# Unrolling the batch loop, PSUM banks of its own for the expert part, and k's projection at the head of a slot

## The chip, the cores and the metric

One NeuronCore of a Trainium2 chip runs the kernel. The metric is the device time of one execution in microseconds; a program of this kind is timed several times and the median is given. The profile is of one execution. TensorE (PE) does the matmuls, VectorE (DVE), ScalarE (ACT) and GpSimd (POOL) the rest, and the queue of SyncE (SP) issues most of the transfers. The engines run their own instruction streams in order and meet at semaphores.

## What is computed

The input x has 8 batches of 1024 rows of 256 values. Each batch goes through linear attention with 16 heads of 32, a decay mask on half of the heads and key smearing, then through a capacity-limited expert part that works on the 127 rows with the highest router weight:

```python
mod = (_silu(L0_c) @ L0_wmod).reshape(L0_c.shape[0], 6, 1, -1)
h = _layernorm(x) * (1 + ca) + sa
x = x + ga * attn(h)      # q, k: softmax over 32; smear; tril(q k^T * mask); normalise; v; silu(p) * o @ W_out; ln
h = _layernorm(x) * (1 + cb) + sb
x = x + gb * ffn(h)
# ffn: weights = h @ router_w + router_b; top 127 of 1024; gather; rmsnorm; rope; 16-head attention of 127 x 127
#      with the gathered mask; wo; rmsnorm; gelu(w1); w2; times the row's weight; scatter back
```

## The kernel before

A batch is cut into 8 tiles of 128 rows. The program of each engine is written out by hand as a sequence of slots, `slot_work(b, i, ...)`, one for each tile, so a batch has slots 0 to 7. In the slot of tile t an engine does the attention of tile t, the tail (output product, layernorm, second modulation) of tile t-1, the projections of q and k for tile t+1, the transposes of z for tile t+2 and the first layernorm of tile t+3. Batch 0 and batch 7 are written out; batches 1 to 6 are one hardware loop, `Fori(1, B - 1)`, on each of the five engines.

The expert part of batch b-1 runs inside the slots of batch b. It is cut into parts (`wbc`, `thr`, `place`, `index`, `hnT`, `qkv`, ..., `gT`, `w2`), and `hook(h)` at place h = 4i + 0..3 of slot i runs the parts that a table gives to that place: `wbc` at 4 (slot 1), `thr` at 8 (slot 2), `place` at 9, `index` at 10, `hnT` at 16 (slot 4), `qkv` at 17, `gT` at 28 and `w2` at 29 (slot 7). Batch 0 has no expert work in its slots; after batch 7 the parts run one after the other.

PSUM has eight banks of 128 x 512 float32, `ps[:, bank, :]`. Bank 0 takes q's projection, bank 1 k's projection and, in its first half, the output product y; bank 2 the transposed q and bank 3 the smeared keys, and both the scores; bank 4 v's projection, the sums and z's transposes; bank 5 p's projection, the denominators and the transposed gate. Banks 6 and 7 take the expert part's products. In the kernel before, bank 6 also takes two products of the attention: the natural-order keys (transposes at L866, copied out to `k_nat` by ScalarE at L1214) and U (L895, copied to `Uc` at L1224). So each of these waits until the last reader of the expert part's last product in bank 6 is done, which `settle(b, h)` finds by going back over the hooks; and each hook at place 2 or 3 of a slot waits for `u_ready`.

The order of TensorE in a slot: transposes of q (L846), smeared keys (L825, L832), k's projection of the next tile (L747, L749, L750, bias L757), bias and projection of v and p, hook, first half of the scores (L812), natural-order keys (L866), q's projection of the next tile, z's transposes (L740), denominators (L797), second half of the scores, hook, output product of the tile before (L804), U (L895), state (L902), gate transposes (L789), hook, sums (L912), hook. "The head of a slot" is the first of these.

VectorE in a slot: the maxima of the next tile's k (L1450, n = 1), a first layernorm statistic, k minus its maximum (L1458, `k_shifted`), cumulative key sums (the scans at L1483), hook, gate (L1507), probabilities (L1588, `probs_a`), k's sum (L1468), the maxima of q (L1450, n = 0) and q's shift (L1462, `q_shifted`), k's scaling, reciprocal of the denominators (L1493), second probabilities (L1604), hook, then the tail with y's last reader L1521 (`y_used`), and the gated output L1500 (`ogT_ready`), whose source are the sums. GpSimd multiplies `qz` (L587), which the denominators need, and the gate by the reciprocals (L593). ScalarE copies the transposed q (L1200) and the smeared keys (L1204) out of PSUM, makes `ksd` (L1189) from them, and makes z of tile t+3 (L1164, L1168) at a slot's end.

In the loop the values that semaphores are compared with depend on the batch, so they are computed in registers; `counted` keeps such a count for the semaphores that an engine uses against itself. The wait ahead of k's projection is

```python
pe.wait_ge(zT_ready, t + 1)
after(pe, k_shifted, t)
after(pe, y_used, t - 2)
```

where t is here the tile projected, the next one.

## Time and profile before

| | us |
|---|---|
| median of 3 runs | 1783.15 |
| lowest, highest | 1774.02, 1784.79 |
| profiled execution | 1780.96 |
| its span | 1779.2 |
| TensorE busy | 1491.5 (84%) |
| VectorE busy | 1293.0 (73%) |
| GpSimd busy | 778.8 (44%) |
| ScalarE busy | 688.6 (39%) |
| batch 0, slots 0 to 7 (80.2 to 228.8) | 148.6 |
| one batch of the loop (839.3 to 1044.3) | 205.0 |
| TensorE's mean granted clock, share of full | 0.862 |

The span is what the profile covers; the execution is 1.8 us longer. Busy time is the union of an engine's instructions. A wait stands in the profile at the instruction that waited, with the engine and line that released it; "issue" stands where the profile shows no releaser. The granted clock of TensorE has two levels, 1.2 GHz (0.5) and 2.4 GHz (1.0); a stretch's number is its mean.

### The profile page before, as it was taken

The numbers are of one execution on the slowest core, as the hardware profiler recorded it, in microseconds if no ns is written. First come the engines' busy times: TensorE is split into PE (matmuls) and PEld (weight loads), VectorE is DVE, ScalarE is ACT, GpSimd is POOL, SyncE is SP. The second block draws the span as 40 slices with busy tenths as digits, with TensorE's granted clock in tenths as the row PEclk, the third lists the DMA queues.
The fourth block names the chain that finished last, engine by engine and source line by source line (L and its number), as shares of the span: only waits on it lengthen the run. The fifth ranks groups of instructions, "written<-read, shape, count | busy, mean of one in ns | idle before, by whom it ended". The sixth has DMA issues, their size and how long they took to land.

```text
span 1779.2 us, 45220 instructions
## 1 busy us (share of the span) xinstructions
PE 1491.5 (84%) x17176; PEld 1016.2 (57%) x17176; DVE 1293.0 (73%) x3389; ACT 688.6 (39%) x1311; POOL 778.8 (44%) x1125
## 2 busy tenths in 40 slices
PE   3399997898889998898889988899878998899245
PEld 1166665575557665676566665576555765566233
DVE  6579898776887679766977678876787768875421
ACT  2443453434534444343524434353534344342221
POOL 3445545534463354534554344633455244632300
PEclk8689998898888898789978898798989899898656
DMA  6000110100110010100111001100101001100000
GB/s 194 27 8 26 32 44 16 43 14 20 40 33 23 16 47 8 40 22 17 46 14 40 16 20 37 37 25 11 47 16 43 11 22 40 32 13 10 25 15 3
DMA packets 66449, 53.17 MB, mean 30 GB/s; under 512 B 32816, under 2 KB 60096, under 8 KB 66240
## 3 DMA queue, kind: packets, MB, share of 16 engines
q1 hardware_dynamic: 40992, 43.76, 7.7%
q0 software_dynamic: 25248, 6.49, 2.3%
q8 instruction: 147, 2.41, 0.6%
q14 instruction: 62, 0.51, 0.1%
HBM read 32.12 MB, written 17.87 MB: 28 GB/s over the span
## 4 chain that ended last, share of the span: by engine, by line
PE 39%; DVE 21%; issue 17%; POOL 11%; ACT 9%; DMA 1%; SPq 1%; POOLq 0%; DVEq 0%; ACTq 0%
PE ps L804 5%; PE ps L812 4%; PE ps L747 3%; PE ps L749 3%; PE ps L750 2%; PE ps L797 2%; POOL rs L550 2%; PE ps L1038 2%; PE ps L825 2%; DVE qkt L1483 2%; PE ps L1050 2%; DVE big L1648 2%; PE ps L1015 2%; PE ps L866 1%; DVE stage L1604 1%
## 5 line engine op out<-in xcount | busy, mean ns | idle before, releaser
L550 POOL TENSOR_TENSOR rs<-ve,nhalf 128x1 f32<-128x1 f32 x192 | 125.3, 653 | 373.2 <-DVE ve L1418 373.0
L747 PE MATMUL ps<-Whl,zT 128*128 128x512 f16 x512 | 206.6, 403 | 7.2 <-ACT zT L1158 7.0
L593 POOL TENSOR_TENSOR gate<-gate,rec 128x512 f32<-128x512 f32 x64 | 67.3, 1052 | 327.0 <-DVE rec L1493 326.8
L749 PE MATMUL ps<-Whl,zT 128*128 128x512 f16 x512 | 205.2, 401 | 0.0
L750 PE MATMUL ps<-Whl,zT 128*128 128x512 f16 x512 | 203.9, 398 | 0.0
L1450 DVE TENSOR_REDUCE qk_max<-ps 128x16 f32<-128x512 f32 x128 | 87.7, 685 | 148.4 <-PE ps L757 143.4
L804 PE MATMUL ps<-Wo_s,ogT 128*128 128x256 f32 x512 | 167.2, 484 | 4.0 <-DVE ogT L1500 4.0
L812 PE MATMUL ps<-qkt 32*128 32x128 f32 x2048 | 165.7, 302 | 0.1
L812 PEld LDWEIGHTS ps<-qkt 32*128 32x128 f32 x2048 | 139.4, 203 | 15.4 <-issue 12.4
L1174 ACT ACTIVATE qk_e<-qk_e,w_max 128x512 f32<-128x512 f32 x128 | 92.1, 719 | 127.4 <-DVE qk_e L1458 82.2
L804 PEld LDWEIGHTS ps<-Wo_s,ogT 128*128 128x128 f32 x512 | 120.6, 244 | 30.6 <-issue 6.9
L1164 ACT ACTIVATE z<-hbuf,z_shift,rs 128x256 f32<-128x256 f32 x64 | 38.4, 600 | 208.3 <-POOL z_shift L558 208.3
L866 PE MATMUL ps<-ident,qkt 128*128 128x128 f32 x256 | 49.5, 324 | 62.4 <-DVE GE L1662 29.2
L797 PE MATMUL ps<-blocks,qkt 128*128 128x4 f32 x512 | 72.5, 265 | 28.1 <-POOL qkt L587 22.4
L750 PEld LDWEIGHTS ps<-Whl,zT 128*128 128x128 f16 x512 | 52.5, 102 | 67.4 <-issue 12.0
L747 PEld LDWEIGHTS ps<-Whl,zT 128*128 128x128 f16 x512 | 52.0, 101 | 67.3 <-issue 30.7
L1224 ACT ACTIVATE Uc<-ps 128x128 f32<-128x128 f32 x64 | 17.3, 270 | 188.3 <-PE ps L895 188.2
L797 PEld LDWEIGHTS ps<-blocks,qkt 128*128 128x128 f32 x512 | 69.4, 211 | 32.6 <-POOL qkt L587 25.1
L587 POOL TENSOR_TENSOR qkt<-qkt 128x512 f32<-128x512 f32 x64 | 83.3, 1302 | 0.0
L1604 DVE TENSOR_TENSOR stage<-ps,mask 128x1024 f32<-128x1024 f32 x64 | 74.8, 1169 | 11.3 <-PE ps L812 11.3
L1588 DVE TENSOR_TENSOR stage<-ps,mask 128x1024 f32<-128x1024 f32 x64 | 77.7, 1214 | 4.7 <-PE ps L812 4.7
L564 POOL TENSOR_TENSOR zhl<-z,zhl 128x256 f16<-128x256 f32 x64 | 44.6, 697 | 78.5 <-ACT zhl L1168 78.5
(325 smaller groups left out, 3623.1 us busy)
## 6 DMA issues: line engine op xcount, KB each, us to landing
xt<-in_L_attn_x_dram SPq DMA_DIRECT2D x64, 128.0 KB, 2.5
out_dram<-ob SPq DMA_DIRECT2D x64, 128.0 KB, 1.7
x_rows<-x SPq DMA_DIRECT2D x64, 128.0 KB, 2.3
mod_b<-mod_rows SPq DMA_DIRECT2D x8, 640.0 KB, 4.0
mod_f<-mod_rows SPq DMA_DIRECT2D x8, 384.0 KB, 4.7
Wf<-in_L_ffn_w_dram SPq DMA_DIRECT2D x2, 1024.0 KB, 8.8
mod_a<-mod_rows SPq DMA_DIRECT2D x8, 256.0 KB, 3.5
big<-in_L_wmod_dram SPq DMA_DIRECT2D x1, 1536.0 KB
```

The costliest lines, as they stand in the source:

```text
L550: pool.tensor_tensor(dst, src, nhalf[0:dst.shape[0], :], ALU.pow).then_inc(done, 1)
L587: pool.tensor_tensor(qz, zcum, qT, ALU.mult).then_inc(qz_ready, 1)
L747: pe.matmul(ps[:, bank, :], zT[:, i % 2, 0, c, :], Whl[:, 0, c, nn], start=(first and c == 0), stop=False)
L749: pe.matmul(ps[:, bank, :], zT[:, i % 2, 0, c, :], Whl[:, 1, c, nn], start=False, stop=False)
L750: mm = pe.matmul(ps[:, bank, :], zT[:, i % 2, 1, c, :], Whl[:, 0, c, nn], start=False, stop=(not first and c == DC - 1))
L797: mm = pe.matmul(ps[:, 5, 4 * g:4 * (g + 1)], qz[:, g, :], blocks[:], start=True, stop=True)
L804: mm = pe.matmul(ps[:, 1, 0:D], ogT[:, c, :], Wo_s[:, c, :], start=(c == 0), stop=(c == EC - 1))
L812: mm = pe.matmul(ps[:, 2 + r % 2, g * P:(g + 1) * P], ksT[q, g, :], qT[q, g, :], start=True, stop=True)
L1174: act.activation(rows, rows, ACT.Exp, scale=w_max[:, n:n + 1]).then_inc((q_exp, k_exp)[n], 1)
L1450: step(dve.tensor_reduce(qk_max[:, n, :], ps[:, n, :].rearrange("p (h d) -> p h d", d=HD), AX, ALU.max))
L1588: dve.tensor_tensor(probs[:, 0:2].rearrange("p r g i -> p r (g i)"), ps[:, 2:4, :], mask[:, 0:2].rearrange("p r g i -> p r (g i)"), ALU.mu ...
L1604: dve.tensor_tensor(probs[:, 2:4].rearrange("p r g i -> p r (g i)"), ps[:, 2:4, :], mask[:, 2:4].rearrange("p r g i -> p r (g i)"), ALU.mu ...
```

## The change

It has three parts.

1. The hardware loop over batches 1 to 6 is written out on all five engines. The register values become constants.
2. Banks 6 and 7 are the expert part's alone. The natural-order keys go to bank 1, behind k's shift of the next tile, and U goes to bank 0, behind q's shift of the next tile. `settle`, its table and the hooks' waits for `u_ready` are gone. `wbc` waits for `w2_used` of the expert batch before. q's projection waits until U of the tile before has been copied out.
3. k's projection of the next tile, with its bias, becomes the first work of a slot on TensorE.

The numbers of engine instructions in a batch and their shapes stay; nothing is moved on the other engines.

```diff
-    at = {"n": 0, "batch": None, "first": 0, "per": 0, "start": 0}
...
+    at = {"n": 0}
...
     def sync():
-        eng.wait_ge(sem, value())
+        eng.wait_ge(sem, at["n"])
...
             def project_q(t, i):
                 pe.wait_ge(zT_ready, t + 1)
                 after(pe, q_shifted, t)
+                after(pe, u_ready, t - 1)
...
-            def output(t, keys):
+            def output(t):
                 pe.wait_ge(ogT_ready, t + 1)
-                pe.wait_ge(k_shifted, keys)
...
+                if more:
+                    project_k(t + 1, i + 1)
+                    bias_k()
                 pe.wait_ge(k_scaled, t + 1)
                 pe.wait_ge(q_exp, t + 1)
                 after(pe, probs_b, t)
...
                 smeared_keys(i).then_inc(kT_psum, 1)
-                if more:
-                    project_k(t + 1, i + 1)
-                    bias_k()
                 bias_v_p(t)
...
-                if i > 0:
-                    if not first:
-                        settle(b - 1, 4 * i)
-                elif not first:
-                    pe.wait_ge(s["w2_used"], b)
-                after(pe, u_ready, t)
+                pe.wait_ge(k_shifted, t + 2 if more else t + 1)
                 for g in range(G):
-                    mm = pe.transpose(ps[:, 6, g * P:(g + 1) * P], ksT[:, g, :], ident[:])
+                    mm = pe.transpose(ps[:, 1, g * P:(g + 1) * P], ksT[:, g, :], ident[:])
...
                 if tail:
-                    output(t - 1, t + 2 if more else t + 1)
-                if not first:
-                    settle(b - 1, 4 * i + 1)
+                    output(t - 1)
...
-                pe.wait_ge(k_nat_ready, t + 1)
+                pe.wait_ge(q_shifted, t + 2 if more else t + 1)
...
-                        mm = pe.matmul(ps[q, 6, g * HD:(g + 1) * HD], k_nat[:, g, q], val, start=True, stop=True)
+                        mm = pe.matmul(ps[q, 0, g * HD:(g + 1) * HD], k_nat[:, g, q], val, start=True, stop=True)
...
                 if part == "wbc":
+                    pe.wait_ge(s["w2_used"], b + 1)
                     pe.wait_ge(s["wf_ready"], b + 1)
...
                 def hook(h):
-                    if h % 4 > 1:
-
-                        pe.wait_ge(u_ready, b * NT + h // 4 + 1)
...
-            with pe.Fori(1, B - 1) as b:
+            for b in range(1, B - 1):
                 batch(b, False, False)
             batch(B - 1, False, True)
-            pe.wait_ge(s["w2_used"], B)
-            output(B * NT - 1, B * NT)
+            output(B * NT - 1)
```

TensorE's stream at the start of slot 2 of a batch, before (L846 q's transposes, L825 and L832 the keys, L747 to L757 the projection of k and the bias rows):

```order
L912 MATMUL ps<-stage,v 32x128 x15
L846 MATMUL ps<-ident,qk_e 128x128 [waits q_exp,probs_b,k_scaled,u_ready]
L846 MATMUL ps<-ident,qk_e 128x128 x3
L825 MATMUL ps<-stage,qk_e 32x128 x16
L832 MATMUL ps<-smear_e,qk_e 32x1 x16
L747 MATMUL ps<-Whl,zT 128x512 [waits y_used,k_shifted,zT_ready]
```

And of the change (L726 to L736 the projection and bias, L828 q's transposes, L804 and L811 the keys):

```order
L884 MATMUL ps<-stage,v 32x128 x15
L726 MATMUL ps<-Whl,zT 128x512 [waits y_used,k_shifted,zT_ready]
L728 MATMUL ps<-Whl,zT 128x512
L729 MATMUL ps<-Whl,zT 128x512
L736 MATMUL ps<-bias,ones_bf 128x512
L828 MATMUL ps<-ident,qk_e 128x128 [waits probs_b,q_exp,k_scaled]
L804 MATMUL ps<-stage,qk_e 32x128 x16
L811 MATMUL ps<-smear_e,qk_e 32x1 x16
L736 MATMUL ps<-bias,ones_bf 128x512 [waits ogT_ready]
```

The projection with its waits for `y_used` and `k_shifted` now stands ahead of q's transposes and the keys, and directly ahead of the bias row that waits for ogT stand the keys.

TensorE's stream around the natural-order keys in the same slot, before (L927 is the part `thr`, L866 the keys' transposes, L797 the denominators):

```order
L927 MATMUL ps<-ident,thr 128x128 [waits rmin_ready]
L812 MATMUL ps<-qkt 128x128 [waits qT_ready,ks_ready]
L866 MATMUL ps<-ident,qkt 128x128 [waits u_ready,ge_ready]
L866 MATMUL ps<-ident,qkt 128x128 x3
L747 MATMUL ps<-Whl,zT 128x512 [waits q_shifted,zT_ready]
L797 MATMUL ps<-blocks,qkt 128x4 [waits gate_ready,qz_ready]
```

And of the change (L900 `thr`, L840 the keys' transposes, L777 the denominators):

```order
L900 MATMUL ps<-ident,thr 128x128 [waits rmin_ready]
L791 MATMUL ps<-qkt 128x128 [waits qT_ready,ks_ready]
L840 MATMUL ps<-ident,qkt 128x128 [waits k_shifted]
L840 MATMUL ps<-ident,qkt 128x128 x3
L726 MATMUL ps<-Whl,zT 128x512 [waits u_ready,q_shifted,zT_ready]
L777 MATMUL ps<-blocks,qkt 128x4 [waits gate_ready,qz_ready]
```

The order is the same; the wait for ge_ready, a reader of the expert part's bank, is replaced by the wait for k_shifted.

The end of the loop on TensorE, before:

```order
L912 MATMUL ps<-stage,v 32x128 x15
L1096 REGISTER_ALU [waits u_ready]
L1096 COMPARE_AND_BRANCH
L846 MATMUL ps<-ident,qk_e 128x128 [waits probs_b,q_exp,k_scaled]
```

After the change the rows L1096 stand nowhere; the sums of slot 7 are followed by the projection of k of the next batch's slot 0, as in the second piece.

## Rows read from the trace of the kernel before

**Rows 1.** Page, part 1: busy us (share of the span), instructions.
```profile
PE 1491.5 (84%) x17176; PEld 1016.2 (57%) x17176; DVE 1293.0 (73%) x3389; ACT 688.6 (39%) x1311; POOL 778.8 (44%) x1125
```
**Rows 2.** Page, costliest groups: count, busy and mean, idle before with releasers.
```profile
L866 PE MATMUL ps<-ident,qkt 128*128 128x128 f32 x256 | 49.5, 324 | 62.4 <-DVE GE L1662 29.2 <-ACT hnT L1238 15.5 <-ACT qkfT L1238 8.8
```
**Rows 3.** Windows: slots 2, 4, 7; stretch, length, busy by engine, clock, DMA.
```profile
core 0: us, PE busy (x) PEld busy (x) DVE busy (x) ACT busy (x) POOL busy (x), PEclk, DMA share, GB/s
...
875.70:906.10 30.40, 23.40 (x278) 15.40 (x274) 27.11 (x82) 9.19 (x19) 11.00 (x17) 0.83 0.04 11
...
930.60:960.20 29.60, 26.24 (x282) 17.23 (x279) 25.45 (x73) 11.60 (x20) 12.00 (x19) 0.83 0.13 43
...
1018.40:1044.30 25.90, 21.30 (x278) 15.24 (x277) 15.49 (x41) 11.18 (x17) 11.58 (x14) 1.00 0.07 16
```
**Rows 4.** Waits, 839.3 to 1044.4: us in total, times, longest.
```profile
PE ps L866 <- DVE GE L1662: 4.2, 1, 4.2
...
PE ps L797 <- POOL qkt L587: 3.3, 1, 3.3
...
PE ps L866 <- ACT hnT L1238: 2.2, 1, 2.2
...
PE ps L866 <- ACT qkfT L1238: 1.5, 1, 1.5
...
PE ps L866 <- ACT mrowT L1238: 1.0, 1, 1.0
```
**Rows 5.** Waits, whole span.
```profile
DVE qk_max L1450 <- PE ps L757: 143.4, 67, 6.1
...
PE ps L846 <- issue: 16.0, 5, 3.5
```
**Rows 6.** Windows at the loop's edge: three with a jump, the last without.
```profile
631.60:651.60 20.00, 17.05 (x191) 10.87 (x189) 14.78 (x37) 7.48 (x14) 10.98 (x18) 0.91 0.12 30
...
1246.00:1268.60 22.60, 18.84 (x188) 12.16 (x188) 14.73 (x37) 7.40 (x14) 10.90 (x17) 0.85 0.11 26
423.90:448.20 24.30, 20.14 (x189) 13.17 (x189) 15.36 (x41) 7.37 (x14) 10.82 (x17) 0.79 0.10 25
...
1450.60:1469.80 19.20, 17.63 (x192) 11.26 (x188) 14.92 (x37) 7.03 (x14) 10.82 (x18) 0.91 0.12 29
```
**Rows 7.** Timeline of slot 2: start, length, instruction, idle before with releaser.
```profile
877.18 0.47 DVE L1521 SCALAR_TENSOR_TENSOR t<-ps,mv,mod_b 128x256 f32<-128x256 f32 x1
...
880.48 0.39 PE L757 MATMUL ps<-bias,ones_bf 32*128 32x512 bf16 x2 [0.91 <-DVE ogT L1500]
...
886.17 0.69 DVE L1458 TENSOR_TENSOR qk_e<-ps,qk_max 128x512 f32<-128x512 f32 x1
...
890.85 1.11 PE L866 MATMUL ps<-ident,qkt 128*128 128x128 f32 x4 [4.17 <-DVE GE L1662]
...
892.44 0.67 DVE L1468 TENSOR_REDUCE k_sum<-qk_e 128x16 f32<-128x512 f32 x1
...
894.87 0.69 DVE L1450 TENSOR_REDUCE qk_max<-ps 128x16 f32<-128x512 f32 x1 [1.76 <-PE ps L757]
```
**Rows 8.** Timeline of slot 7: qz and the denominators.
```profile
822.58 1.27 POOL L587 TENSOR_TENSOR qkt<-qkt 128x512 f32<-128x512 f32 x1
...
825.87 1.01 PE L797 MATMUL ps<-blocks,qkt 128*128 128x4 f32 x8
```
**Rows 9.** Timeline of slot 4: the denominators.
```profile
945.25 1.84 PE L797 MATMUL ps<-blocks,qkt 128*128 128x4 f32 x8 [0.91 <-DVE gate L1507]
```
**Rows 10.** Timeline of a plain slot, batch 0, slot 6.
```profile
194.32 0.66 PE L846 MATMUL ps<-ident,qk_e 128*128 128x128 f32 x4
...
196.28 0.39 PE L747 MATMUL ps<-Whl,zT 128*128 128x512 f16 x1
...
198.10 0.69 DVE L1450 TENSOR_REDUCE qk_max<-ps 128x16 f32<-128x512 f32 x1 [1.15 <-PE ps L757]
...
198.46 0.59 ACT L1204 ACTIVATE qkt<-ps 128x512 f32<-128x512 f32 x1
```

More of the change, by code:

```diff
@@ L27, in counted @@
 def counted(eng, sem):
-    at = {"n": 0, "batch": None, "first": 0, "per": 0, "start": 0}
-    def value():
-        if at["batch"] is None:
-            return at["n"]
-        return (at["batch"] - at["first"]) * at["per"] + at["n"]
+    at = {"n": 0}
     def step(ins):
@@ L47, in link @@
         sync()
-    return link, step, sync, at
-def enter_loop(at, batch, first, per):
-    at["batch"], at["first"], at["per"], at["start"] = batch, first, per, at["n"]
-def leave_loop(at, batches):
-    steps = at["n"] - at["start"]
-    assert steps == at["per"], f"{steps} steps in a batch, {at['per']} stated"
-    at["n"] = at["start"] + steps * batches
-    at["batch"] = None
+    return link, step, sync
 def fourth(b, i):
@@ L465, in _ @@
             batch(0, True, False)
-            with sp.Fori(1, B - 1) as b:
+            for b in range(1, B - 1):
                 batch(b, False, False)
@@ L689, in _ @@
             batch(0, True, False)
-            with pool.Fori(1, B - 1) as b:
-                enter_loop(at, b, 1, POOL_LINKS)
+            for b in range(1, B - 1):
                 batch(b, False, False)
-            leave_loop(at, B - 2)
             batch(B - 1, False, True)
@@ L1095, in _ @@
             batch(0, True, False)
-            with pe.Fori(1, B - 1) as b:
+            for b in range(1, B - 1):
                 batch(b, False, False)
             batch(B - 1, False, True)
-            pe.wait_ge(s["w2_used"], B)
-            output(B * NT - 1, B * NT)
+            output(B * NT - 1)
             for part in PARTS:
@@ L1310, in _ @@
             batch(0, True, False)
-            with act.Fori(1, B - 1) as b:
-                enter_loop(at, b, 1, 0)
-                enter_loop(fat, b, 1, 6)
+            for b in range(1, B - 1):
                 batch(b, False, False)
-            leave_loop(at, B - 2)
-            leave_loop(fat, B - 2)
             batch(B - 1, False, True)
@@ L1839, in _ @@
             batch(0, True, False)
-            with dve.Fori(1, B - 1) as b:
-                enter_loop(at, b, 1, DVE_LINKS)
-                enter_loop(fat, b, 1, FDVE_LINKS)
+            for b in range(1, B - 1):
                 batch(b, False, False)
-            leave_loop(at, B - 2)
-            leave_loop(fat, B - 2)
             batch(B - 1, False, True)
```

34 lines of the change are left out of this document (8 added, 26 removed).

## The prediction

> **What bounds the kernel now.** I read the head of the page first: TensorE is busy 84% of the span, VectorE 73% [rows 1]. TensorE is the fullest engine, but neither is full enough to be called the bound by that alone, so each slot has to be read for itself. The profiled execution took 1781.0 us around a span of 1779.2; the median of the three timed runs is 1783.2. The sum below is made against 1781.0, and the median may stand some 2 us above it.
>
> The page's costliest groups say where TensorE idles: L866, the transposes of the natural-order keys, has 62.4 us of idle time ahead of it, far more than any other TensorE group in the part that the loop repeats [rows 2]. Next the busy time by slot, for one batch, 839.3 to 1044.3. Slot 2 (875.7 to 906.1) has VectorE at 27.1 of 30.4 us and TensorE at 23.4: VectorE sets it. Slot 4 (930.6 to 960.2) is shared, 26.2 against 25.5 of 29.6. Slot 7 has TensorE at 21.3 of 25.9 and VectorE at 15.5: there TensorE works or waits, and what it waits for sets the slot [rows 3]. The waits of that batch name the releasers. Ahead of L866: 4.2 us for GE (thr, slot 2), 2.2 for hnT (slot 4), 1.5 for qkfT (gT, slot 7), 1.0 for mrowT (wbc, slot 1). All four are readers of the expert part's bank 6, none is an input of the transposes. A fifth wait, 3.3 us of L797 for POOL in slot 3, has nothing to do with a bank [rows 4].
>
> The last view is the loop's edge. Five times in the run TensorE stands idle ahead of L846, the head of a slot, with no releaser that the profile shows, 16.0 us in all and 3.5 at most [rows 5]. These are the five backward jumps of the loop; at the sixth passage the loop ends and no such wait stands. That passage is a trial of the unrolled code inside the old trace.
>
> **Part 1: the loop is written out.** It removes the jump and register arithmetic; no engine instruction is added. From the end of the last sums of a batch to the head of slot 1, the passages with a jump take 20.0 us (three of them, within 0.2), 24.3 and 22.6: a mean of 21.4. The passage without takes 19.2 [rows 6]. So the edge gives 2.2 us where its idle time alone says 3.2: without the pause TensorE comes sooner to work that VectorE and GpSimd have not prepared. Five times 2.2 is **11 us**. Bounds: 0.8 each (20.0 less 19.2), 4 us; and 5.1 each (24.3 less 19.2), 25 us. I take the mean. The longer program must be fetched, but the straight parts before and after the loop (batch 0 and the last) show no such pause, so I charge nothing; if that cover fails, the nearest price is one 3.2 us pause.
>
> One rule speaks against this part. The Trainium skill (Advanced Engine Details and Errata, Control Flow Timing) prices a compare-and-branch at about 108 ns. By that page alone, an estimate, the five jumps would be worth 0.5 us. The trace does not bear it out as the whole price: the 16.0 us stand at the five jumps and nowhere else [rows 5].
>
> **Part 2: banks 6 and 7 belong to the expert part.** The keys' transposes go to bank 1 and wait for k_shifted of the next tile, the products U go to bank 0 and wait for q_shifted. What is gained is not the wait but what lies behind it.
> - Slot 2: the 4.2 us wait for GE goes. L866 starts at 890.85; behind it the projection of q ends near 894.8 and VectorE, done with L1468 at 893.11, waits 1.76 us for it [rows 7]. VectorE sets this slot, so the gain is its wait: 1.8 us in seven batches, **12.6**. The rest of the 4.2 turns into TensorE waiting at L797 or L812 for the gate product and probs_a, which VectorE makes before L1468. Bounds: 0.9 a batch, if the delay of part 3 counts against it, and 4.2 in full; 6 and 29.
> - Slot 7: the wait for qkfT goes, 1.5 us. Here the next gate, qz, ends at 823.84 while L797 begins at 825.87 [rows 8]; 1.5 us earlier it is still ready. TensorE sets the slot, so it counts in full, in the six batches whose slot 7 has it: **9**. Bounds 0 and 9.
> - Slot 4: the 2.2 us wait for hnT goes, but L797 waits anyway, 0.91 us, for the gate product [rows 9], which VectorE reaches only after the angles' dozen small instructions. The wait moves there. I take 0.4 a batch, **3**; bounds 0 and 2.2 each (15).
> - Slot 1: the wait for mrowT, 1.0 us. Slot 2 then begins with VectorE late, so I take half: **3.5**; bounds 0 and 7.
> - Slots 5 and 6: TensorE is never held long; **2** for what is left of the 62.4; bounds 0 and 3.
>
> The new waits: k_shifted in slot 2 comes at 886.86 (L1458), when TensorE has just ended the scores (its wait begins at 890.85 less 4.17, 886.68), so it costs 0.2 [rows 7]. The wait for q_shifted stands behind the output product, and u_ready of the tile before is a slot old when q's projection asks for it. All at 0, covered by the scores; without that cover each late k_shifted would hold L866, the q projection and all behind.
>
> **Part 3: k's projection is first in the slot.** In a plain slot (batch 0) the transposes and key products run from 194.32 to 196.28, 2.0 us; k's projection with its bias from there to about 198.0, 1.7 us [rows 10]. In the other order VectorE gets k 2.0 us sooner, and the transposed q and k come 1.7 later. This buys almost nothing: L1450 waits for k until 198.10, but the scans behind it also need ksd, and ScalarE copies the keys only from 198.46, still busy before that with the next tile's z. The keys would now be in PSUM at 194.3 + 3.7 = 198.0: just in time, no loss. Taken at **0**; bounds minus 0.3 and plus 0.3 in each of 63 slots, 19 us either way.
> It also puts the wait for y_used at the slot's head, with everything of TensorE queued behind it. In slot 2 L1521 ends at 877.65, 1.9 us after the head (875.7),. Before, v's bias row began at 880.48 [rows 7]. Now it begins at 877.65 plus 3.7, 881.3: 0.9 us later. ogT holds it no more, since VectorE makes it as before. The wait for rmin that follows there (VectorE's) takes it up, so 0.
>
> **Sum.** 11 + 12.6 + 9 + 3 + 3.5 + 2 = 41; 1781.0 - 41 = **1740 us**, and against the median 1783 about 1742; I say 1740. Low ends together leave 1781 - 10 = 1771, and with part 3's loss 1790; high ends together (25 + 29 + 9 + 15 + 7 + 3 = 88, and 19) leave 1674.
>
> **Rivals.**
> 1. *All idle time comes back* (14%). The 62.4 and 16.0 us go in full, since a shorter idle also keeps the clock up: the slots with the long waits have TensorE at 0.83 of its 2.4 GHz, slot 7 at 1.00 [rows 3]. 1781 - 78 = 1703. Against: VectorE fills slot 2.
> 2. *The waits only move* (17%). TensorE arrives earlier at VectorE's and GpSimd's results everywhere, as at the sixth passage. Part 1 gives 4, slot 7 half (4.5), slot 2 the low end (6): 1781 - 15 = 1766 to 1771. For it: 27.1 of 30.4 us in slot 2, and the 3.3 us for POOL in slot 3 that nothing touches.
> 3. *The wait for y_used at the head decides, slower* (7%). Place: L1521 against the slot's head. If in every slot VectorE lags as in slot 2, the bias rows start 0.9 us later in 63 slots, 57 us, with only part 1 and slot 7 (20) to set against it: 1781 + 57 - 20 = 1818. It decides from where L1521 ends more than about 1 us after the head. In slot 2 it does; most slots have it done before the head, which speaks against.
> 4. *The pause is not the jump's* (3%): it comes back at the same five places in the written-out code. Against it stands the sixth passage, without pause [rows 6]. 1740 + 11 = 1751.
>
> **How the numbers follow.** The forecast case has 59%. The likeliest total is 1740; the range must leave out 2 in 10 at most. Rival 1's 1703 is inside from 1697, rival 2's upper end and part of the low-end sum from 1778: range 1697 to 1778. A change of 1% (18 us) is about what measurements of this kernel can tell from none. Faster by over 1% (below 1765): nearly all of the forecast case, rivals 1 and 4: 0.75. Within 1%: rival 2 and a little of the forecast: 0.18. Slower: rival 3: 0.07.
>
> **What would show it.** In the new profile: no idle time ahead of the head of a slot without a releaser (part 1). The keys' transposes with under 10 us ahead of them instead of 62, and the wait of L1450 for the q projection in slot 2 gone, while the denominators' matmuls wait more, for gate and POOL (part 2). L1450's waits for L757 shrink from 143 us in all [rows 5], the scans start at most 0.4 us sooner in a slot (part 3). Slot 7 under 25 us, slots 5 and 6 unchanged. I am wrong if the head of slots shows waits for L1521's line, if POOL's chain to qz holds the denominators in plain slots, or if the clock rises in slots 5 and 6, where no wait is removed.

## The result

The changed kernel takes **1736.9 us** (median of four runs, 1725.6 to 1738.9), the kernel before 1781.0 beside it: ratio **0.974**, 95% interval 0.969 to 0.979. The forecast was 1740. The total is right. Of its terms some are right in size and one (slot 4) is missed. The part that was set to zero, the early projection, costs time by its work, 8.5 us of it in slot 7; it came out level because 3.8 us were won at the start of the program and because TensorE's clock was low for less of the time.

The profiled execution of the changed kernel took 1738.9 us around a span of 1737.1. First its busy time from the page, and three TensorE groups (L840 is the old L866, the keys' transposes; L777 the old L797, the denominators; L726 the old L747, the first line of a projection), each with its idle time ahead and what released it:

```profile
PE 1495.8 (86%) x17176; PEld 1014.0 (58%) x17176; DVE 1295.6 (75%) x3389; ACT 684.9 (39%) x1311; POOL 768.0 (44%) x1125
...
L726 PE MATMUL ps<-Whl,zT 128*128 128x512 f16 x512 | 203.0, 396 | 36.0 <-DVE t L1467 19.3 <-POOL stage L526 9.4 <-ACT zT L1108 6.9
L777 PE MATMUL ps<-blocks,qkt 128*128 128x4 f32 x512 | 73.7, 267 | 56.5 <-DVE gate L1453 36.5 <-POOL qkt L568 19.7
L840 PE MATMUL ps<-ident,qkt 128*128 128x128 f32 x256 | 44.4, 298 | 1.2 <-DVE qk_e L1404 0.2
```

The busy times are nearly those of [rows 1], in a span that is 42 us shorter. The 62.4 us ahead of the keys' transposes [rows 2] are 1.2 us. Ahead of the denominators stand 56.5 us, most of it for the gate and for GpSimd's qz, and 19.3 us are new at the projection that now heads a slot, for y's last reader (L1467, the old L1521). From the waits of the whole span (line, releaser: us in all, times, longest):

```profile
PE ps L777 <- DVE gate L1453: 36.5, 14, 3.9
...
PE ps L777 <- POOL qkt L568: 19.7, 14, 3.4
PE ps L726 <- DVE t L1467: 19.3, 11, 2.6
...
PE ps L811 <- issue: 0.2, 1, 0.2
...
DVE qk_max L1396 <- PE ps L736: 49.3, 36, 3.6
```

No idle time without a releaser is left ahead of a slot's head (16.0 us in [rows 5]), and VectorE's waits for k's and q's projections are 49.3 us, where they were 143.4. The wait of VectorE for q's projection in slot 2 [rows 7] is gone: the maxima at 863.42 follow without idle time. Two rows of TensorE and one of VectorE from the timeline of slot 2 (start, length, instruction, idle before):

```profile
848.44 0.41 PE L726 MATMUL ps<-Whl,zT 128*128 128x512 f16 x1 [2.59 <-DVE t L1467]
...
861.92 1.49 PE L777 MATMUL ps<-blocks,qkt 128*128 128x4 f32 x8 [1.43 <-DVE gate L1453]
```

```profile
863.42 0.68 DVE L1396 TENSOR_REDUCE qk_max<-ps 128x16 f32<-128x512 f32 x1
```

The windows of the same batch: slots 0, 2, 4, 6 and 7, and, last, slot 6 of batch 1. Each window runs from the last sums of one tile to those of the next. Columns: stretch, its length, busy time by engine, granted TensorE clock, DMA share, GB/s.

```profile
core 0: us, PE busy (x) PEld busy (x) DVE busy (x) ACT busy (x) POOL busy (x), PEclk, DMA share, GB/s
809.40:827.10 17.70, 16.05 (x196) 10.18 (x188) 14.77 (x36) 7.03 (x14) 10.71 (x18) 1.00 0.12 32
845.60:874.40 28.80, 24.70 (x285) 17.03 (x273) 27.58 (x84) 9.94 (x20) 10.82 (x17) 0.82 0.04 11
...
896.00:926.30 30.30, 25.30 (x278) 16.65 (x270) 25.31 (x71) 11.17 (x20) 11.54 (x18) 0.83 0.12 40
953.90:982.50 28.60, 27.94 (x309) 20.38 (x303) 17.80 (x45) 9.26 (x18) 10.18 (x17) 0.82 0.04 11
982.50:1008.60 26.10, 25.27 (x296) 16.75 (x287) 16.45 (x44) 11.87 (x18) 11.11 (x15) 1.00 0.05 17
364.10:388.00 23.90, 23.24 (x312) 17.24 (x304) 16.91 (x42) 9.30 (x18) 10.03 (x17) 1.00 0.06 19
```

These windows are not cut like those of [rows 3], which run from the head of one slot to the head of the next. For slot 2 that makes no difference: 30.4 us before, 28.8 now, and still VectorE's (27.58 of 28.80). For slots 4 and 7 it does. Cut from sums to sums, the kernel before has 28.5 us in slot 4 and 26.2 in slot 7 of the batch of [rows 3]; the changed kernel has 30.3 and 26.1, so that slot 4 is longer and slot 7 the same. Cut from head to head, slot 7 goes from 25.9 to 22.5 us (986.3 to 1008.8). But the old 25.9 end behind the loop's jump: 3.13 of them are its pause.

```profile
1044.25 0.77 PE L846 MATMUL ps<-ident,qk_e 128*128 128x128 f32 x4 [3.13 <-issue]
```

The two slots 6 (953.9 and 364.1) show the second actor of this case: the same work takes 28.6 us at a granted clock of 0.82 and 23.9 at 1.00.

### Where the 42 us are, slot by slot

Every slot here is measured from the start of the last matmul of one tile's sums to that of the next, in the profiled execution of each kernel, and the seven slots of the same number in batches 1 to 7 are added up. "Half clock" is how long, in these batches, the trace's clock records stand at 1.2 GHz, and not 2.4. All in us; batch 0 runs from 68 us into the span. What follows the last sums took 131.3 before and 131.1 in the changed kernel.

| kernel | batch 0 | s0 | s1 | s2 | s3 | s4 | s5 | s6 | s7 | half clock |
|---|---|---|---|---|---|---|---|---|---|---|
| before | 160.6 | 142.5 | 134.6 | 213.9 | 163.8 | 198.0 | 192.8 | 192.6 | 181.1 | 321 |
| u_only | 155.8 | 131.2 | 133.7 | 219.0 | 152.1 | 195.7 | 193.1 | 188.1 | 182.8 | 276 |
| b_only | 160.3 | 137.9 | 129.3 | 200.7 | 167.8 | 199.9 | 191.2 | 197.6 | 170.2 | 307 |
| k_only | 151.8 | 143.3 | 134.8 | 216.8 | 154.3 | 199.2 | 195.3 | 185.8 | 208.0 | 304 |
| ub | 156.3 | 131.2 | 125.8 | 201.1 | 166.2 | 199.0 | 190.8 | 197.5 | 170.2 | 304 |
| changed | 152.5 | 128.3 | 127.9 | 205.3 | 151.3 | 207.2 | 188.6 | 198.3 | 178.7 | 276 |
| k_at7 | 156.3 | 126.6 | 125.9 | 201.4 | 163.0 | 201.7 | 189.3 | 181.1 | 178.7 | 256 |
| k_not7 | 153.0 | 140.3 | 126.5 | 202.2 | 148.8 | 206.5 | 193.5 | 169.7 | 170.2 | 215 |
| k_not127 | 153.4 | 132.8 | 125.4 | 201.2 | 160.4 | 204.0 | 188.6 | 192.6 | 170.2 | 270 |

Slots 1 and 7 have next to no half clock in nearly all of these kernels (k_only, with 41 us in slot 7, is the exception), so their columns are clean prices. In the others a change of the work and one of the clock stand in the same number.

### The profile page after: what moved, and what is told of

Same layout as the page of the kernel before. It is cut to its first block, busy times and chain, and to the rows that moved or that the text cites. A ratio compares the mean times of both kernels' runs of the same rounds, so it can differ in the third digit from the quotient of the medians.

```text
span 1737.1 us, 43357 instructions
## 1 busy us (share of the span) xinstructions
PE 1495.8 (86%) x17176; PEld 1014.0 (58%) x17176; DVE 1295.6 (75%) x3389; ACT 684.9 (39%) x1311; POOL 768.0 (44%) x1125
## 4 chain that ended last, share of the span: by engine, by line
PE 45%; DVE 23%; POOL 12%; issue 11%; ACT 6%; DMA 1%; SPq 1%; POOLq 0%; DVEq 0%; ACTq 0%
PE ps L783 5%; PE ps L791 5%; PE ps L726 3%; PE ps L728 3%; PE ps L729 3%; PE ps L777 2%; PE ps L804 2%; DVE big L1594 2%; POOL rs L531 2%; DVE qkt L1429 2%; PE ps L1011 2%; PE ps L1023 2%; PE ps L736 2%; PE ps L988 1%; PE ps L874 1%
## 5 line engine op out<-in xcount | busy, mean ns | idle before, releaser
L726 PE MATMUL ps<-Whl,zT 128*128 128x512 f16 x512 | 203.0, 396 | 36.0 <-DVE t L1467 19.3
L728 PE MATMUL ps<-Whl,zT 128*128 128x512 f16 x512 | 202.3, 395 | 0.0
L729 PE MATMUL ps<-Whl,zT 128*128 128x512 f16 x512 | 202.3, 395 | 0.0
L1396 DVE TENSOR_REDUCE qk_max<-ps 128x16 f32<-128x512 f32 x128 | 87.5, 684 | 49.5 <-PE ps L736 49.3
L777 PE MATMUL ps<-blocks,qkt 128*128 128x4 f32 x512 | 73.7, 267 | 56.5 <-DVE gate L1453 36.5
L726 PEld LDWEIGHTS ps<-Whl,zT 128*128 128x128 f16 x512 | 51.2, 100 | 103.2 <-issue 67.6
L777 PEld LDWEIGHTS ps<-blocks,qkt 128*128 128x128 f32 x512 | 70.1, 212 | 62.5 <-POOL qkt L568 34.1
L1429 DVE TENSOR_TENSOR_SCAN qkt<-decay,qkt,ksd 128x128 f32<-128x128 f32 x112 | 65.5, 626 | 22.0 <-ACT ksd L1139 22.0
L736 PE MATMUL ps<-bias,ones_bf 32*128 32x512 bf16 x256 | 76.4, 394 | 2.8 <-DVE ogT L1446 2.8
```

What stands on the lines that cost most here:

```text
L726: pe.matmul(ps[:, bank, :], zT[:, i % 2, 0, c, :], Whl[:, 0, c, nn], start=(first and c == 0), stop=False)
L728: pe.matmul(ps[:, bank, :], zT[:, i % 2, 0, c, :], Whl[:, 1, c, nn], start=False, stop=False)
L729: mm = pe.matmul(ps[:, bank, :], zT[:, i % 2, 1, c, :], Whl[:, 0, c, nn], start=False, stop=(not first and c == DC - 1))
L736: return pe.matmul(ps[:, bank, :], ones_bf[rows, :], bias3[rows, E * n:E * (n + 1)], start=first, stop=not first)
L777: mm = pe.matmul(ps[:, 5, 4 * g:4 * (g + 1)], qz[:, g, :], blocks[:], start=True, stop=True)
L1396: step(dve.tensor_reduce(qk_max[:, n, :], ps[:, n, :].rearrange("p (h d) -> p h d", d=HD), AX, ALU.max))
```

## The experiments

Twelve kernels, all but two of them recombinations of the three parts of the change. The name says which part is in: U the loop written out, B the banks, K the early projection of k.

### Each part alone, and two together

**u_only** is the kernel before with `for b in range(1, B - 1)` in place of `Fori` on the five engines, and with plain numbers for the counts in registers.

> The loop written out alone; banks and order as before. My prediction's sum: the edge gives 2.2 us at each of five jumps, 11 us, ratio 0.994; no wait without a releaser ahead of L846's transposes, slots 1 to 7 as before. Rival (the waits only move): 4 us or less, ratio 0.998, since VectorE and GpSimd are then late in the slot behind the edge. Rival (the edge is worth its idle time and the clock behind it): 16 to 25 us, ratio 0.986 to 0.991.

Measured: 1758.0 us, ratio 0.989 (0.984 to 0.994), 20 us by the ratio. Three edges between batches, from the last sums of a batch to those of slot 0, were 24.3, 20.0 and 20.2 us long in the kernel before. Their windows are now alike:

```profile
623.10:642.40 19.30, 17.72 (x196) 11.26 (x189) 14.82 (x37) 7.03 (x14) 10.93 (x18) 0.91 0.12 29
821.70:841.00 19.30, 17.75 (x200) 11.47 (x192) 14.87 (x37) 7.03 (x14) 10.97 (x18) 0.91 0.12 29
1221.00:1240.30 19.30, 17.74 (x200) 11.45 (x189) 14.89 (x37) 7.03 (x14) 10.97 (x18) 0.91 0.12 28
```

This is the length of the one passage without a jump, to 0.1 us [rows 6]; the old trace held the answer. Column s0 falls by 11.3. The rest of the gain in this trace, 17 us, is in slots that the jump doesn't touch (batch 0 4.8, slot 3 11.7, slot 6 4.5, against 5.1 more in slot 2), and half clock fell by 45 us, which can pay for it only if most of it fell on a busy TensorE. The trace does not show why it fell.

**b_only** has the keys' transposes in bank 1, U in bank 0, and no `settle`:

```diff
-                after(pe, u_ready, t)
+                pe.wait_ge(k_shifted, t + 2 if more else t + 1)
                 for g in range(G):
-                    mm = pe.transpose(ps[:, 6, g * P:(g + 1) * P], ksT[:, g, :], ident[:])
+                    mm = pe.transpose(ps[:, 1, g * P:(g + 1) * P], ksT[:, g, :], ident[:])
```

> The banks alone; loop and order as before. My prediction's sum: 12.6 (slot 2) + 9 (slot 7) + 3 + 3.5 + 2 = 30 us, ratio 0.983. Rival (the waits only move): half or less, ratio 0.992 or more, with the idle time ahead of the keys' transposes gone and more of it ahead of the denominators; slot 7 as long as before. The trace of the changed kernel, where slot 7 takes 26.1 us from sums to sums against 26.2 before, speaks for the rival in slot 7.

Measured: 1753.1 us, ratio 0.982 (0.977 to 0.987). Windows of slots 2, 4 and 7 in one batch; before, cut in the same way, they were 30.4, 28.5 and 26.2 us:

```profile
862.40:891.30 28.90, 24.94 (x280) 17.10 (x273) 27.38 (x83) 9.49 (x19) 11.02 (x17) 0.82 0.03 10
916.00:944.20 28.20, 24.18 (x278) 15.86 (x274) 24.28 (x69) 11.15 (x20) 11.20 (x17) 0.88 0.12 41
999.80:1024.50 24.70, 24.70 (x296) 16.75 (x288) 16.27 (x43) 11.87 (x18) 11.46 (x15) 1.00 0.06 17
```

Slot 7 is now filled by TensorE without a gap, 24.70 of 24.70 us: the 1.5 us count in full. Slot 2 is 1.5 us shorter, slot 1 1.1 (column s1 less 5.3). Slot 4 is at 28.2 to 28.5 us in six of seven batches, as before, and in sum not shorter (+1.9).

**k_only** moves the projection in the kernel before:

```diff
+                if more:
+                    project_k(t + 1, i + 1)
+                    bias_k()
                 pe.wait_ge(k_scaled, t + 1)
...
                 smeared_keys(i).then_inc(kT_psum, 1)
-                if more:
-                    project_k(t + 1, i + 1)
-                    bias_k()
```

> k's projection at the head of the slot alone; loop and banks as before. My prediction's sum: 0, at most 19 us either way, ratio 1.000. Rival A (VectorE is the bound of the plain slots, so an earlier k gains there): batch 0 is 8 us shorter, as in the changed kernel, and the ratio is 0.99 to 0.995. Rival B (the wait for y_used at the head decides): slots 1 and 2 are longer by 1 to 2 us each and the ratio is above 1.005.

Measured: 1803.8 us, ratio **1.012** (1.007 to 1.016): a loss of 20 us. In the profiled execution it stands in slot 7, 208.0 against 181.1: 28.0 us instead of 26.2 in three batches, and 32.8 to 33.7 in three others. The longest, by its window:

```profile
1012.30:1046.00 33.70, 31.04 (x293) 20.50 (x285) 17.93 (x49) 11.98 (x18) 11.55 (x16) 0.80 0.04 13
```

The clock is at 0.80 in a slot that had 1.00 before. So the later work costs 1.8 us, and where the low clock falls into the slot, 5 more. Of the 26.9 us in this column some 11 are the work, and the rest is half clock (41 us of it, 3 before).

**ub** is U and B without K.

> The changed kernel without its third part: loop written out and banks, k's projection where it was. My prediction's sum: all of the gain, 41 us, as part 3 was taken at 0: ratio 0.977, the same as the changed kernel within 0.3%. If k's projection at the head carries the 8 us of batch 0 and more, the ratio is 0.98 to 0.99; if its wait for y_used costs in slots 1 and 2, this kernel is faster than the changed one, ratio 0.965 to 0.970.

Measured: 1738.8 us, ratio 0.975 (0.971 to 0.979). By the ratios U (20 us) and B (32) add up to 52, and together they give 44; with intervals of 7 to 8 us either way these can't be told apart. The whole gain of the change is there without its third part.

### With the early projection on top

**u_k** and **b_k** complete the combinations.

> Loop written out and the early projection of k, but the banks shared with the expert part as before. With the early projection alone slot 7 was 28.0 us, and 33 in three batches, against 26.2. If this loss belongs to the shared banks (keys' transposes must wait for gT's reader, itself later by the late gelu), it stays here: the loop's 20 us and the loss of 20 cancel, about 1784 us, ratio 1.000. If the long slots of 33 us belonged to the jump's slot edge, they go: slot 7 28.0 everywhere, about 1765 us, ratio 0.990. If the early projection is neutral here as it is with own banks: 1758 us, ratio 0.986.

Measured: 1786.6 us, ratio 1.004 (1.001 to 1.008). The long slots 7 are not the loop's: they are here too, beside one of 27.9 in the next batch with the same work.

```profile
807.00:839.80 32.80, 30.14 (x296) 19.97 (x285) 16.80 (x44) 11.97 (x18) 11.10 (x15) 0.84 0.04 13
1014.40:1042.30 27.90, 25.24 (x293) 16.73 (x284) 16.34 (x43) 11.97 (x18) 11.05 (x15) 1.00 0.05 16
```

> Banks of its own for the expert part and the early projection, with the loop. If the loss of the early projection with shared banks (20 us) is made by their waits (the keys' transposes behind gT's reader in slot 7), it is gone here and the time is that of own banks alone, 1753 us, give or take the 9 us that slot 7 loses and batch 0 wins: 1750 to 1762, ratio 0.982 to 0.988. If the loss goes with the loop's edge: 1773 us, ratio 0.994.

Measured: 1752.3 us, ratio 0.984 (0.979 to 0.989), level with b_only. Slot 7 is 26.1 us in every batch of the loop, never 28 or 33. So in the whole K costs 20 us (k_only) to 28 (u_k against u_only) with shared banks, and nothing that the intervals could show with banks of its own, with the loop or without. In slot 7 at full clock the two are much closer, 1.8 us and 1.5: most of the difference is that half clock fell into the long slots with shared banks, 41 and 27 us of it, and into none with banks of its own. Why it fell there is not shown.

### What K costs in slot 7

In slot 7 K takes back what B gave: 24.6 us without it (ub), 26.1 with it. Two kernels turn this on and off by itself. k_at7 is ub with K in slot 7 alone; k_not7 is the changed kernel with the old place in slot 7:

```diff
-                if more:
+                if more and (first or i != 7):
                     project_k(t + 1, i + 1)
                     bias_k()
```

and the same call under the opposite condition behind the smeared keys.

> Loop written out and own banks, and the early projection of k in slot 7 of batches 1 to 6 alone. Theory A (ScalarE's chain in slot 7): slot 7 goes from 24.6 to 26.1 us in six batches, 9 us more than written out with own banks (1738.8), about 1748 us, ratio 0.980, and batch 0 keeps its 156 us. Theory B (no loss of its own in slot 7): 1739 us, ratio 0.975.

Measured: 1732.9 us, ratio 0.975 (0.971 to 0.979).

> The changed kernel, but in slot 7 of batches 1 to 7 the projection of the next tile's k stands in its old place, behind the transposes of q and the products of the keys. Theory A (the early projection makes ScalarE's serial chain of slot 7 start 1.75 us later: copies of q and k, table load, gelu, table load, exp, v, tanh; the gate and the denominators hang on its end): slot 7 goes from 26.1 back to 24.6 us in six batches, 9 us less than the changed kernel, about 1728 us, ratio to the kernel before 0.969. Theory B (slot 7 only differs by where the clock falls, and what the early projection costs is spread over all slots with work of the expert part): slot 7 stays at 26 or its loss turns up in slots 4 and 6, about 1737 us, ratio 0.974.

Measured: **1717.4 us, ratio 0.967** (0.961 to 0.972), the lowest of all here, though its interval overlaps that of the changed kernel (0.969 to 0.979). Slots 6 and 7 of one batch and slot 6 of the next in k_at7, then slots 6 and 7 of one batch in k_not7:

```profile
761.30:784.80 23.50, 22.84 (x312) 17.09 (x304) 16.79 (x42) 9.23 (x18) 10.42 (x17) 1.00 0.07 20
784.80:810.80 26.00, 25.17 (x292) 16.71 (x284) 17.67 (x49) 11.87 (x18) 11.51 (x16) 1.00 0.06 16
955.40:983.70 28.30, 27.64 (x312) 20.23 (x300) 17.93 (x47) 9.21 (x18) 10.53 (x17) 0.82 0.04 12
```

```profile
754.70:778.50 23.80, 23.14 (x308) 17.18 (x304) 16.77 (x42) 9.29 (x18) 9.96 (x16) 1.00 0.06 20
778.50:803.20 24.70, 24.70 (x296) 16.77 (x288) 17.71 (x49) 11.76 (x18) 11.98 (x16) 1.00 0.06 17
```

Slot 7 does what theory A says in both directions: 170.2 to 178.7 when K comes, 178.7 to 170.2 when it goes, 8.5 us. The totals don't. In k_at7 the 8.5 us are hidden by slot 6, which is at full clock in every other batch (23.5 us; 28.3 in the others). In k_not7 slot 6 is at full clock in six of seven batches, and column s6 falls by 28.6 us on top of the 8.5; column s0 gives 12 of it back. So 1717 is not the price of slot 7 alone. The single executions say the same: four of the six of k_not7 took 1708.5 to 1720.2 us at a mean granted clock of 0.887 to 0.891, the other two 1731.3 and 1735.2 at 0.876 and 0.873. The changed kernel took 1725.6 at 0.886 and 1736.3 to 1738.9 at 0.875 to 0.878. At like clock k_not7 is thus 1 to 11 us shorter, which fits the 8.5; the rest of the distance of the medians is how often the clock was high.

Now the timelines of slot 7. The changed kernel: the projection of k heads the slot, its bias row and the rows of v and p stand apart (L736), and the transposes of gT (L1017) wait for ScalarE's gelu, which starts 992.76.

```profile
986.25 0.38 PE L726 MATMUL ps<-Whl,zT 128*128 128x512 f16 x1
...
987.64 0.38 PE L736 MATMUL ps<-bias,ones_bf 32*128 32x512 bf16 x1
...
989.92 0.39 PE L736 MATMUL ps<-bias,ones_bf 32*128 32x512 bf16 x2
...
993.83 1.08 PE L1017 MATMUL ps<-ident,big 127*128 127x127 f32 x8 [0.83 <-ACT big L1188]
```

```profile
990.06 0.60 ACT L1154 ACTIVATE qkt<-ps 128x512 f32<-128x512 f32 x1 [0.81 <-PE ps L811]
990.75 0.69 ACT L1139 ACTIVATE ksd<-qkt,eps_d 128x128 f32<-128x128 f32 x2
991.46 1.28 ACT L1188 ACT_TABLE_LOAD   x1
992.76 1.02 ACT L1188 ACTIVATE big<-ps 127x1024 f32<-127x1024 f32 x1
```

And ub, with the projection in its old place (L1207 is the gelu, L1036 the transposes):

```profile
993.66 0.60 PE L844 MATMUL ps<-ident,qk_e 128*128 128x128 f32 x4
...
996.96 0.39 PE L755 MATMUL ps<-bias,ones_bf 32*128 32x512 bf16 x3
...
999.88 1.03 PE L1036 MATMUL ps<-ident,big 127*128 127x127 f32 x8
```

```profile
998.40 1.02 ACT L1207 ACTIVATE big<-ps 127x1024 f32<-127x1024 f32 x1
```

From the first matmul of the slot's attention to the transposes of gT it is 6.22 us in ub (993.66 to 999.88) and 7.58 in the changed kernel (986.25 to 993.83), 1.36 more. Of this, 0.83 is the wait for the gelu. On ScalarE, which works in order, it stands behind the copies of the transposed q and the keys, which the early projection holds back; then come `ksd`, a table load and 1.02 us of gelu. Another 0.32 is that the bias rows, one group of three before, are two groups, each with its own 0.32 us. Most of the last 0.2 is the last matmul ahead of the wait: it counts in full, 0.38 us, where otherwise the next one starts 0.22 behind it. After the transposes both take the same (13.9 us to the last sums). So the chain is the one of theory A, but the place where it is felt is its middle, the gelu, and not its end: the denominators wait for nothing here.

The second group of bias rows is paid in other slots too, where TensorE sets the pace. In the loop's batches of the kernels with banks of their own, slot 6 takes 23.45 us without the early projection and 23.80 with it at full clock, and slot 5 takes 25.7 and 26.1 us with 3.4 us of half clock, 27.2 to 27.4 and 27.6 to 27.7 with 6.8. That is 0.35 us in each, some 5 us over the seven batches.

**tanh_k** and **tanh_old** take the cause away: the changed kernel and ub with `ACT.Tanh` for `ACT.Gelu_apprx_tanh` in the part `w1`. Slot 7 then has no table load (two of 1.28 us before), and the output is not the reference's.

> The changed kernel, but the expert part's gelu is replaced by a tanh (another function of the same values: the output is not the reference's). Tanh shares ScalarE's table with exp, so the two table loads of slot 7 (1.28 us each) go. Theory A (what the early projection costs in slot 7 is the delay of ScalarE's serial chain): the chain ends 2.6 us sooner, more than the 1.75 us that the early projection adds, so slot 7 falls from 26.1 to 24.6 us or less, and is within 0.3 us of the same kernel with the old place of the projection; 9 us or more less than the changed kernel, 1728 us or less, ratio 0.969 or less. Theory B (the later products of the keys delay VectorE's scans and with them the slot, whatever ScalarE does): slot 7 stays 1.5 us longer than with the old place, ratio 0.974.

Measured: 1732.4 us, ratio 0.975 (0.970 to 0.979).

> Loop written out, own banks, the projection of k in its old place, and tanh for gelu as in the kernel beside it (output not the reference's). Theory A: slot 7, 24.6 us with gelu, falls to where TensorE sets it (it is busy 21.3 of it), 23 to 24.3 us; ratio 0.969 to 0.973. Theory B: 24.6 us as with gelu, 1738 us, ratio 0.975.

Measured: 1739.7 us, ratio 0.978 (0.974 to 0.983). Slot 7 of tanh_k, then of tanh_old:

```profile
982.20:1007.20 25.00, 25.00 (x293) 16.81 (x284) 16.66 (x43) 9.30 (x16) 11.31 (x15) 1.00 0.06 17
```

```profile
986.20:1011.00 24.80, 24.79 (x296) 16.76 (x285) 17.58 (x43) 9.41 (x16) 11.70 (x15) 1.00 0.05 18
```

Without the two loads the early projection costs 0.2 us in slot 7, not 1.5, and TensorE works all of it. That is theory A's 0.3 or less. Two of its figures missed: tanh_k is at 25.0 and not 24.6, since the second bias group stays; and tanh_old did not fall, since in ub TensorE already filled slot 7:

```profile
791.50:816.20 24.70, 24.70 (x296) 16.76 (x288) 16.27 (x43) 11.87 (x18) 11.46 (x15) 1.00 0.06 17
```

The expectation took TensorE's 21.3 us for this slot from [rows 3], a window that starts at the slot's head and so leaves out the 3.70 us of expert products ahead of it. The ratios show neither, for the clock fell elsewhere again (slot 6 of tanh_k is at 27.1 us in four batches where k_not7 has 23.8).

### Slots 4, 1 and 2

**k_not47** puts slot 4 back to the old place too, **k_not127** (of slot 7's kernel) slots 1 and 2.

> As the kernel with the old place in slot 7, and the old place in slot 4 of batches 1 to 7 too. Theory A (slot 4, 28.6 to 30.8 us in the changed kernel against 28.3 with the old place, loses for the same reason, work that hangs on ScalarE's copy of the keys): 1 to 1.5 us less in seven batches, about 1720 us, ratio 0.965. Theory B (slots 3 and 4 trade half-clock time between them, 20.8 + 30.4 against 24.5 + 28.3): no difference to the kernel with slot 7 alone, about 1728 us, ratio 0.969.

Measured: 1719.6 us, ratio 0.969 (0.963 to 0.974). Slot 4 is 29.5 or 29.6 us in six batches, as in k_not7. This speaks for theory B: K itself costs little or nothing in slot 4, and that slots 3 and 4 of the changed kernel take 21 and 30 us where ub has 24.5 and 28.3 is half clock standing in the one or in the other. A cost of up to 1.7 us a batch is not excluded, since slot 4 has 10.2 us of half clock here and 6.8 in k_not7 (with 3.4 and 3.2 in slot 3).

> Early projection of k, but in slots 1, 2 and 7 of batches 1 to 7 the old place. Slots 1 and 2 are those whose head waits for the read-out of the output before (2.6 us at most, 19.3 us in all in the changed kernel). If VectorE takes these waits up, as the prediction has it (slots 1 and 2 take 18.0 + 28.9 us with the early projection, 18.0 + 28.8 with the old place), the time is that of the kernel with slot 7 alone in its old place, 1717 us, ratio 0.967, within 3 us. If they count, 1 us in each of 14 slots comes back: 1703 us, ratio 0.959.

Measured: 1731.6 us, ratio 0.974 (0.970 to 0.979). The slots in question, s1 + s2, are 326.6 us against 328.7 in k_not7: 0.3 us a batch. VectorE takes the waits for y's reader up, as the prediction said. Yet the median is 14 us above that of k_not7, against the expectation of 3 at most, and nothing in the work asks for it: s3 is 11.6 us longer and s6 22.9, s0 and s5 12 shorter, with 270 us of half clock against 215. All six executions of k_not127 ran at a mean clock of 0.869 to 0.877, in 1727.0 to 1736.9 us; the two of k_not7 at such a clock took 1731.3 and 1735.2. So the 14 us are the four executions of k_not7 at a higher clock, and the intervals of the two ratios overlap.

## Why the prediction came out right, step by step

**Part 1, the loop, 11 us: right in size and place.** In u_only slot 0 gives 11.3. The mean of 21.4 against 19.2 holds what the prediction did not say: three edges give 0.8 each, and two (24.3 and 22.8) give 5.3 and 3.5; these were the ones at a clock of 0.79 and 0.85, against 0.91 [rows 6]. So the low bound was the price of the jump in an undisturbed edge, and the mean added clock. The kernel as a whole gained 20 us from part 1 alone. The 9 us beyond the forecast lie in slots without a jump. The 0.8 hold for shared banks only, where other waits take up most of the pause. With banks of its own an edge with the jump takes 20.6 to 21.2 us in b_k where the changed kernel has 19.3, both with 3.4 us of half clock; and the one edge of b_only without any takes 21.4 where ub has 17.8: there the pause counts in full.

The pause belongs to the jump: the four kernels with the loop have 16.0 to 17.0 us of it, at five heads, and the kernels without have none there. So the price of a compare-and-branch, which the prediction quotes as a rival rule with 0.5 us for all five as its estimate, is not what a jump costs here. What the pause consists of can be seen in part. The traces also record the transfers that bring instructions, 16 KB each on queue 8, about one in 11 us. In the kernel before, at each of the five jumps and nowhere else, three come close together: one 2 us ahead of the end of the last sums, one 0.2 to 0.3 us behind it, which takes 1.0 to 1.4 us, and one as the work goes on. Two more at each of five jumps are ten, and by ten the two pages differ, before and after (transfers, MB, share):

```profile
q8 instruction: 147, 2.41, 0.6%
```

```profile
q8 instruction: 137, 2.24, 0.5%
```

The Trainium skill (Runtime: NRT & Kernel Launch, Instruction fetch mechanics) says that a taken branch whose target is not in the instruction memory's current pages stalls until the page is fetched. The trace agrees, with a fetch of 1.0 to 1.4 us inside each pause of 3.0 to 3.5. The pause is longest where this transfer is longest (2.96 us with 0.97, 3.49 with 1.43), and less the transfer it is 2.0 to 2.1 us at every jump. What fills these 2 us stays open.

**Part 2, the banks, 30 us: right as a sum (32 by the ratio), mostly in its terms.** Slot 2 12.6, measured 13.2 in b_only. Slot 7 9, measured 10.9: 1.6 us in five batches and 3.2 in the one that had stood at a low clock. Slot 1 3.5, measured 5.3: the wait of 1.0 us comes back in full, and it was wrong to take half. Slot 4 3, measured 1.9 us more: a miss, the wait moved in full. The prediction's reading of slot 7, TensorE busy for 21.3 of 25.9 us, counts the jump's 3.13 us as part of the slot [rows 3]; with the wait of 1.5 us that is the whole of its idle time, so "TensorE sets the slot" was right. Slots 5 and 6 2, measured 1.6 less and 5.0 more, with 11 us more half clock in slot 6. The new waits cost next to nothing: L840 waits 0.2 us for `k_shifted` in the whole span, and U (L867) for nothing.

**Part 3, the early projection, 0 us: the number held by luck, the step failed.** Against ub it is 0.0 in the profiled executions (last sums at 1606.0 us in both) and 2 us in the medians. But it is 3.8 us won in batch 0, most of it in slot 0 (29.8 to 26.7 us); 20.0 won in slots 0, 3 and 5 and 15.3 lost in slots 1, 2, 4 and 6, in which half clock also moved; and **8.5 us lost in slot 7**. What is clean of the clock is a loss: 8.5 us in slot 7, some 5 in slots 5 and 6, 1 to 2 in slot 1. Against it stand the 3.8 us of batch 0 and 28 us less of half clock (304 to 276). The 3.8 come from the start of the program, where the slot's head no longer waits for ScalarE's exponentials; the waits there in ub, then in the changed kernel:

```profile
PE ps L844 <- ACT qk_e L1143: 12.3, 1, 12.3
```

```profile
PE ps L726 <- POOL stage L526: 9.4, 1, 9.4
```

They do not always come: tanh_k, with the same batch 0, takes 155.9 us for it, as long as ub.

The prediction looked at a plain slot and asked only whether the scans get the keys in time. There it was right: the slot takes 17.2 us before and after, and the scans start 0.2 us sooner in their slot (the maxima 1.2 us sooner, not 2.0). The scans of batch 0, slot 6, before (the slot's head is at 194.32 [rows 10]), and the maxima and scans after (the head at 186.2):

```profile
200.10 1.34 DVE L1483 TENSOR_TENSOR_SCAN qkt<-decay,qkt,ksd 128x128 f32<-128x128 f32 x2
```

```profile
188.78 0.69 DVE L1396 TENSOR_REDUCE qk_max<-ps 128x16 f32<-128x512 f32 x1
...
191.78 1.57 DVE L1429 TENSOR_TENSOR_SCAN qkt<-decay,qkt,ksd 128x128 f32<-128x128 f32 x2 [0.67 <-ACT ksd L1139]
```

It did not go through the slots with expert work for other work that stands behind the same copies on ScalarE. In slot 7 there is some, the gelu, and the 9 us of part 2 there are nearly all given back. Nor did it count the second group of bias rows, 0.32 us. With shared banks the same step was worth 20 us of loss. Tried alone, it would have been judged harmful.

**The signs.** These came as said: no idle heads, the keys' transposes under 10 us, the wait of slot 2 gone, more idle time ahead of the denominators (28.1 to 56.5 us), 143 us of VectorE's waits shrunk to 49 (34 of the 94 are there without the early projection, in ub), the scans within 0.4 us. Slot 7 under 25 us came only in the windows of [rows 3], with 22.5 us, and there it says nothing, since the jump's pause alone took 3.13 us out of the 25.9; cut from sums to sums it did not come, 26.1 us. Slots 5 and 6 are unchanged only as a pair (385.4 and 386.9 us). Of the three signs that were to prove the forecast wrong, the first did appear: slot heads wait 19.3 us for y's last reader. It cost 0.3 us a batch (k_not127 against k_not7), so the sign was badly chosen: the prediction's own text had named the wait that would take it up. The other two did not: in the plain slots of batch 0 the denominators wait 1.9 us for POOL (2.5 before), and half clock in slots 5 and 6 is 99 us where it was 102. Rival 3, which built on the first sign, is out. Rival 4 is out, since the pauses are gone in every kernel that is written out. Rival 2, waits only move, describes slot 4, and the denominators, but not the sum. Rival 1 had one thing right that the forecast left out, that the clock is part of the answer, though not by the mechanism given: in batches 1 to 7 the half clock fell from 321 to 276 us.

**How much of the 42 us is clock** stays open in part. An estimate of what the work gives at the same clock: slot 7 nothing (given and taken), slot 1 7, slot 2 1.5 x 7 = 10, slot 0 0.8 x 5 = 4 (more where an edge now runs at full clock), the first slot of batch 0 4 (30.9 to 26.7), less some 2 in slot 6 (28.2 to 28.6), together about 23 us. The other 19 us are in slots where half clock moved. So of the forecast's 41 us the work gives some 23 in the changed kernel, as the early projection takes back part of what the banks gave, and that the total is right to 3 us is in part luck. The price can be read from slot 6: at 0.82 it takes 28.2 to 28.6 us, at 1.00 23.5 to 23.9, 4.7 us for the one low stretch. What decides whether a given slot 6 gets it is not settled: k_not7 and k_not127 have the same work there, and in the profiled executions one has some in one batch of seven, the other in six.

## What to carry to other kernels

Before removing a wait or a jump, look for a place in the old trace where it is already absent: the sixth passage of the loop gave the length of all edges in u_only to 0.1 us. When a step moves to the head of a slot, follow its delay through every engine that works in order, in each kind of slot; here a table load and a gelu behind the same copies are the main part of 1.5 us in slot 7, and splitting a group of bias rows costs 0.35 us in slots that TensorE fills. Before two windows are compared, see that they are cut at the same instruction and that no jump stands in one of them. And when several parts go in together, time each alone: two of these were worth all of the gain, and the third lost 20 us without the second and nothing measurable with it.

## What the runs showed of the hardware

The granted clock moves a kernel of this length by some 1% without any change in the work. The kernel before shows it best: its 39 timed executions beside the experiments run from 1762.5 to 1788.0 us, the five shortest at a mean granted clock of 0.866 to 0.876, the five longest at 0.856 to 0.859. The medians of k_not7 and k_not127 are 14 us apart with slots 1, 2 and 7 within 2 us; and in u_only 17 us were won in slots that the edit does not touch. The low clock comes in slots whose TensorE is busy for most of the time (slot 6: 27.6 of 28.3 us) as well as in the gappy ones (slot 2: 24.7 of 28.8), and slots 1 and 7 seldom have it. The exceptions stand mostly in k_only and u_k: with slot 7 at 28 us by its work, the clock fell there in some batches and not in others, and the slot took 33. A difference between two versions of under 1% is thus read by columns of equal slots at equal clock, before it is read from the medians.

A jump back over a batch of the loop, some 4,300 matmuls and weight loads, stopped TensorE for 3.0 to 3.5 us each time, with a transfer of 16 KB of instructions inside the stop. The written-out program, with such transfers about every 11 us throughout, had no such stop.
